# A recommendation tower on one core: the dots of each sample by themselves, in a quarter of TensorE's columns

## The chip, the cores and the metric

The kernel runs on one core of one Trainium2 chip. The metric is the device time of one execution in microseconds. Three runs of the kernel before gave a median of 415.16 us (414.57 to 415.28).

## The reference

2048 samples. Each has a vector of 128 dense features and 26 ids, one for each of 26 tables with rows of 128 numbers (1000 to 125000 rows). The 27 vectors of a sample are multiplied with each other, all pairs, and the 351 products of different vectors go with the dense features into three layers:

```python
e = jnp.stack([tbl_0[ids[:, 0]], ..., tbl_25[ids[:, 25]]], axis=1)
combined = jnp.concatenate([dense[:, None, :], e], axis=1)
interactions = jnp.einsum('bfd,bgd->bfg', combined, combined)
z = interactions[:, iu, ju]                      # pairs i < j of 27
h = jnp.concatenate([z, dense], axis=1)          # 479
h = jnp.maximum(h @ W_top1 + b_top1, 0.0)        # 512
h = jnp.maximum(h @ W_top2 + b_top2, 0.0)        # 256
y = h @ W_top3                                   # 1
```

All is in float32.

## The kernel before

The batch is cut into 16 tiles of 128 samples, and two tiles make a pair: 8 pairs, u = 0 to 7. The kernel is a pipeline over pairs, in phases. In phase u TensorE brings in the features of pair u + 1 and multiplies the features of pair u, in 8 steps (k), with the layers of earlier pairs in between. The order of the work is written out by hand in `phase`, and every engine walks the same list and serves its own items. The items are:

- `pick` (line 373): a feature from a small table, by a product of the table with a one-hot matrix that VectorE makes from the ids (line 576, eight instructions for a pick). 16 matmuls with 128 columns of weights and 256 columns moving; table and one-hot are cut in a high and a low part. Nine picks a phase, twelve in the first two.
- `turn` (line 387): 3 or 4 features that POOL has gathered from the large tables (line 353, one indirect DMA for each feature and tile) are transposed, 128 columns each. Ten turns a phase, 34 transposes.
- `dots` (line 401): the products of 32 samples. Four samples lie side by side, 4 x 27 = 108 columns, and are multiplied with themselves, so that PSUM gets 108 x 108 products; the four blocks of 27 x 27 on the diagonal are wanted, the rest is not. A step k has 8 such matmuls. The trace shows two records for each, since float32 goes in two passes. They go to one of two pairs of banks of `ps_g`, by k % 2.
- `mlp1` (line 421), `mlp2` (line 434), `mlp3` (line 442): the three layers. The last has one column of weights (`ones`), 256 columns moving, and two passes.

ScalarE and VectorE copy what TensorE has written: ScalarE all features (lines 491 and 502) and the results of the layers, and the two take turns with the dots, ScalarE the even steps (line 515), VectorE the odd ones (line 596). As the blocks lie on partitions 0, 27, 54 and 81, and an instruction's partitions start at a multiple of 32, a step takes five copies, listed in `PIECES`, into two planes of `zs`. The copies turn (q, g) into (g, q), where q is the place of the four samples in the step.

From `zs` SP stores a tile to a scratch in HBM, four DMAs (line 279), and reads it back transposed as input of the first layer (lines 300 and 303). VectorE splits it into high and low (lines 617 to 625). A step's wait for its copies is `dots_moved[k % 2]`: with two buffers the dots of step k need the copies of step k - 2.

The queues: each of the five engines works through its own list in order. TensorE's queue holds the matmuls with their weight loads, ScalarE's also issues the loads of ids and dense features, SP's all loads of tables and weights and the way of z through HBM.

Of the kernel before, what the change touches and what calls it, by code (L numbers as in the profile page):

```python
# [12 lines left out]
P = 128  # L13
NT = 26
NF = NT + 1
# [6 lines left out]
S = 4  # L22
Q = P // S
TPP = 2
CW = TPP * P
STEPS = 8
H = STEPS // TPP
GQ = TPP * Q // STEPS
TG = 4
NK = (NF - 1) // 2  # L30
ROW = NF - 1
# [3 lines left out]
XR = 5  # L35
DN = 3


PLANES = 2
PIECES = [(0, 0, NF), (1, 0, 2 * NF), (2, 32, 64), (2, 64, 3 * NF), (3, 64, 4 * NF)]  # L40

LOADS = [(0, 112), (112, 125)]
OH_HALVES = [(0, -(-OH // 2)), (-(-OH // 2), OH)]
# [75 lines left out]
def dlrm_tower(nc, dense, dense_cols, ids, ids_rows, ids_rows_extra, gathered, picked, w1_pairs, w1_dense, b1, w2, b2, w3, z_dram,  # L119
# [38 lines left out]
    with ExitStack() as ctx:  # L158
        def sb(name, shape, dt=F32):
            return ctx.enter_context(nc.sbuf_tensor(name, shape, dt))  # L160

        def psum(name, shape):
            return ctx.enter_context(nc.psum_tensor(name, shape, F32))

        def sem(name):
            return ctx.enter_context(nc.semaphore(name))
# [16 lines left out]
        onehot = sb("onehot", [P, VC, CW], F32R)  # L183
        xt = sb("xt", [P, 2, CW, NF])
        dn = sb("dn", [P, DN, CW])
        zs = sb("zs", [P, 2, PLANES, NF, Q])
        w2_sb = sb("w2_sb", [P, M1, N2])
        w3_sb = sb("w3_sb", [P, M2])
        b1_sb = sb("b1_sb", [P, M1])
# [30 lines left out]
        zd = z_dram.rearrange("r s q -> (r s q)")[0:2 * ZR * P].rearrange("(i r s q) -> i r s q", i=2, s=S, q=Q)  # L220

        ps_t = psum("ps_t", [P, 2, TG * P])
        ps_g = psum("ps_g", [P, 2, GQ, P])
        ps_m = psum("ps_m", [P, 2, 2 * CW])

        ident_zeroed = sem("ident_zeroed")
# [17 lines left out]
        onehot_used = sem("onehot_used")  # L244
        tp_ready = sem("tp_ready")
        tp_moved = sem("tp_moved")
        dots_ready = sem("dots_ready")
        dots_moved = [sem(f"dots_moved{i}") for i in range(2)]
        z_stored = [sem(f"z_stored{i}") for i in range(2)]
# [14 lines left out]
        @block.sync  # L264
        def _(sp):
            def load_table(k):
                for first, end in LOADS:
                    sp.dma_start(raws[k][first:end], picked[k].rearrange("(p c) d -> p (c d)", c=VC)[first:end])\
                        .then_inc(raw_loaded[k], 16)

            def store_z(t):

                sp.wait_ge(dots_moved[0], (t + 1) * (H // 2))
                sp.wait_ge(dots_moved[1], (t + 1) * (H // 2))

                if t >= 2:
                    sp.wait_ge(zt_loaded[t % 2], (t // 2) * 16 * (KT + 1))
                for s in range(S):
                    sp.dma_start(zd[t % 2, 0:NF * ROW, s].rearrange("(f g) q -> f g q", f=NF),  # L279
                                 zs[NF * s:NF * s + NF, t % 2, s % PLANES, 0:ROW, :])\  # L280
                        .then_inc(z_stored[t % 2], 16)

            def load_z(t):

                u, tl = divmod(t, TPP)
                if u == 0 and tl == 0:

                    sp.wait_ge(tp_ready, place["pick", EARLY - 1, OH + 2] + 1)
                elif tl == 0 and u == NP - 2:

                    sp.wait_ge(tp_ready, place["pick", NP - 1, 1] + 1)
                elif tl == 0 and u < NP - 2:
                    sp.wait_ge(mlp_ready, layer_place["mlp1", u - 1, M1 - 1] + 1)
                sp.wait_ge(z_stored[t % 2], (t // 2 + 1) * 16 * S)
                lines = zd[t % 2].rearrange("r s q -> r (s q)")
                for k in range(KT):
                    n = min(FPK, ROW - FPK * k)
                    first = FPK * k * NF + 1
                    rows = lines[first:first + n * NF].rearrange("(f g) b -> f g b", f=n)[:, 0:NK]
                    sp.dma_start(zt[u][0:n * NK, k, tl * P:(tl + 1) * P], rows).then_inc(zt_loaded[tl], 16)  # L300
                n = ROW - FPK * (KT - 1)
                rows = lines[ROW * ROW + ROW - NK:ROW * ROW + ROW]
                sp.dma_start(zt[u][n * NK:(n + 1) * NK, KT - 1, tl * P:(tl + 1) * P], rows).then_inc(zt_loaded[tl], 16)

            def store_y(u):

                sp.wait_ge(mlp_moved, layer_place["mlp3", u, 0] + 1)
                sp.dma_start(out[u * CW:(u + 1) * CW].rearrange("(o b) -> o b", o=1), y_sb[:, u % 2]).then_inc(y_stored[u % 2], 16)

            for k in range(OH + EXTRA):  # L310
                load_table(k)
            sp.dma_start(w2_sb[:], w2.rearrange("(k p) n -> p k n", p=P)).then_inc(weights_loaded, 16)
            with nc.allow_non_contiguous_dma(reason="a few hundred words, once"):
                sp.dma_start(w3_sb[:], w3.rearrange("(k p) o -> p (k o)", p=P)).then_inc(weights_loaded, 16)
                sp.dma_start(b1_sb[:], b1.rearrange("(k p) -> p k", p=P)).then_inc(weights_loaded, 16)
                sp.dma_start(b2_sb[:], b2.rearrange("(k p) -> p k", p=P)).then_inc(weights_loaded, 16)

            sp.wait_ge(tp_ready, max(place["pick", EARLY - 1, OH], place["pick", EARLY - 1, OH + 1]) + 1)
            sp.dma_start(w1_raw[0:KP, 0:KT], w1_pairs.rearrange("(k p) n -> p k n", k=KT)).then_inc(w1_loaded, 16)
            sp.dma_start(w1_raw[:, KT], w1_dense).then_inc(w1_loaded, 16)  # L320
            for t in range(TILES - TPP):
                u, tl = divmod(t, TPP)
                store_z(t)
                if tl == 0 and u >= 2:
                    store_y(u - 2)
                load_z(t)
            for t in (TILES - 2, TILES - 1):
                store_z(t)
                load_z(t)
            store_y(NP - 3)  # L330
            store_y(NP - 2)
            store_y(NP - 1)
            for stored in y_stored:
                sp.wait_ge(stored, NP // 2 * 16)
# [24 lines left out]
        def _(pe):  # L359
# [30 lines left out]
            def dots(u, k):  # L390

                if k % H == 0:
                    pe.wait_ge(tp_moved, last_of[u, k // H] + 1)
                if k == 0:
                    pe.wait_ge(dense_moved, u + 1)

                if u or k >= 2:
                    pe.wait_ge(dots_moved[k % 2], u * H + k // 2)
                for q in range(GQ):
                    four = xt[:, u % 2, (k * GQ + q) * S:(k * GQ + q + 1) * S, :].rearrange("p s f -> p (s f)")  # L400
                    mm = nc.tensor.matmul(ps_g[0:S * NF, k % 2, q, 0:S * NF], four, four, start=True, stop=True)  # L401
                mm.then_inc(dots_ready, 1)

            def mlp1(u):
# [40 lines left out]
            pe.wait_ge(ident_ready, 1)  # L445
            pe.wait_ge(ones_ready, 1)
            serve = {"pick": pick, "turn": turn, "dots": dots, "mlp1": mlp1, "mlp2": mlp2, "mlp3": mlp3}
            for work in program:
                if work[0] in serve:
# [3 lines left out]
        def _(act):  # L453
# [51 lines left out]
            def move_dots(u, k):  # L505

                act.wait_ge(dots_ready, u * STEPS + k + 1)
                tl, g = divmod(k, H)
                t = u * TPP + tl
                if g == 0 and t >= 2:  # L510

                    act.wait_ge(z_stored[t % 2], (t // 2) * 16 * S)
                for s, first, end in PIECES:
                    rows = slice(first, end)
                    last = nc.scalar.copy(zs[rows, t % 2, s % PLANES, :, g * GQ:(g + 1) * GQ],  # L515
                                          ps_g[rows, k % 2, :, s * NF:(s + 1) * NF].rearrange("p q g -> p g q"))
                last.then_inc(dots_moved[0], 1)

            def move_w1():
                act.wait_ge(w1_loaded, 32)  # L520
# [38 lines left out]
        def _(dve):  # L559
# [26 lines left out]
            def move_dots(u, k):  # L586

                dve.wait_ge(dots_ready, u * STEPS + k + 1)
                tl, g = divmod(k, H)
                t = u * TPP + tl  # L590
                if g == 1 and t >= 2:

                    dve.wait_ge(z_stored[t % 2], (t // 2) * 16 * S)
                for s, first, end in PIECES:
                    rows = slice(first, end)
                    last = nc.vector.tensor_copy(zs[rows, t % 2, s % PLANES, :, g * GQ:(g + 1) * GQ],  # L596
                                                 ps_g[rows, k % 2, :, s * NF:(s + 1) * NF]
                                                 .rearrange("p q g -> p g q"))
                last.then_inc(dots_moved[1], 1)

            def split_w1():
                dve.wait_ge(w1_high_ready, 1)
# [37 lines left out]
            def next_onehot(v, k):  # L640
                pn = pick_place["pick", v, k] + 1
                if pn < len(picks):
                    make_onehot(*picks[pn][1:])

            dve.wait_ge(row_id_ready, 1)
            make_onehot(0, 0)
            serve = {"table": split_table, "pick": next_onehot, "dots": move_dots, "w1": split_w1, "split": split_zt,
                     "weigh": weigh_h2}
            for work in program:
# [62 lines left out]
```

## Time and profile before

| | |
|---|---|
| median of three runs | 415.16 us |
| the profiled execution | 414.27 us |
| its span, first to last instruction | 412.4 us |
| mean granted TensorE clock | 0.988 |
| TensorE busy | 371.6 us, 3060 matmul records |
| weight loads busy | 353.4 us |
| VectorE busy | 287.6 us |
| ScalarE busy | 179.2 us |
| POOL busy | 250.0 us |

The records of TensorE overlap: a matmul's record lasts longer than its distance to the next one, as they are pipelined. So the time that one costs in a stream is read from the distance of starts, or from the length of a whole piece, not from its mean duration. PE is TensorE, PEld its weight loads, DVE VectorE, ACT ScalarE. A phase in the steady part takes 44.4 us.

### The profile page before, as it was taken

Reading aid. Unit: us, or ns where it says so; the run is one execution under the profiler, and the core shown is the slowest. Engines: PE = TensorE matmul, PEld = TensorE weight load, DVE = VectorE, ACT = ScalarE, POOL = GpSimd, SP = SyncE. Lnnn points to the kernel's source line nnn. Section 1 sums busy time; section 2 is a strip of 40 time slices with the busy share of each in tenths; the row PEclk is TensorE's granted clock in tenths of the full one; section 3 lists DMA queues with packets and bytes.
Section 4 is the critical chain, followed back from the end, with each engine's and each line's share of the span. In section 5 each row is a group of like instructions: output and inputs, shape, how many; then the busy total and the mean of one; then the engine's idle time right before and its main releaser. Section 6 shows DMA issues by size and latency. Waiting matters only on the chain.

```text
span 412.4 us, 8207 instructions
## 1 busy us (share of the span) xinstructions
PE 371.6 (90%) x3060; PEld 353.4 (86%) x3060; DVE 287.6 (70%) x846; ACT 179.2 (43%) x393; POOL 250.0 (61%) x268
## 2 busy tenths in 40 slices
PE   0687689995999999999999999999999999996996
PEld 0575579995999989999999899999999999996985
DVE  1899998886788287946895588738893789845120
ACT  2435444344444345525453454445543445443232
POOL 3877777772577667776777677776777677300000
PEclk9989999998899999999999999999999999999999
DMA  8999425161435243533434252634362343223300
GB/s 234 292 275 285 125 60 148 52 164 42 107 82 150 64 119 94 145 78 108 105 102 112 79 132 70 152 85 114 89 151 70 110 104 81 57 36 61 63 1 1
DMA packets 67963, 45.35 MB, mean 110 GB/s; under 512 B 52193, under 2 KB 59481, under 8 KB 67924
## 3 DMA queue, kind: packets, MB, share of 16 engines
q1 hardware_dynamic: 55716, 16.29, 18.4%
q0 software_dynamic: 8320, 17.06, 15.2%
q10 hardware_dynamic: 3888, 11.49, 8.9%
q8 instruction: 24, 0.39, 0.4%
q14 instruction: 15, 0.12, 0.1%
HBM read 39.05 MB, written 5.76 MB: 109 GB/s over the span
## 4 chain that ended last, share of the span: by engine, by line
PE 79%; DVE 11%; issue 3%; DMA 3%; ACT 2%; SPq 1%; ACTq 0%; DVEq 0%
PE ps_t L373 32%; PE ps_g L401 21%; PE ps_m L421 11%; DVE onehot L576 9%; PE ps_m L434 7%; PE ps_t L387 6%; DMA ids_b<-in_ids_rows 2%; PE ps_m L442 1%; DMA z_scratch<-zs 1%; DVE zs L596 1%; SPq L279 1%; SPq L300 1%; ACT xt L491 0%; DVE table_lo L584 0%; DMA arrived<-z_scratch 0%
## 5 line engine op out<-in xcount | busy, mean ns | idle before, releaser
L353 POOL DMA_INDIRECT x<-in_tbl,idx x260 | 249.2, 958 | 104.1 <-issue 73.0
L576 DVE TENSOR_SCALAR onehot<-ids_b,row_id 125x256 fp32r<-125x256 int32 x576 | 178.9, 380 | 66.7 <-PE ps_t L373 57.0
L373 PE MATMUL ps_t<-onehot,table_lo 125*128 125x256 f32 x576 | 151.6, 300 | 30.0 <-DVE onehot L576 16.7
L373 PEld LDWEIGHTS ps_t<-onehot,table_lo 125*128 125x128 f32 x576 | 112.1, 195 | 37.3 <-issue 24.9
L373 PE MATMUL ps_t<-onehot,table_hi 125*128 125x256 f32 x576 | 143.8, 286 | 0.0
L373 PEld LDWEIGHTS ps_t<-onehot,table_hi 125*128 125x128 f32 x576 | 112.5, 195 | 0.0
L401 PE MATMUL ps_g<-xt 128*108 128x108 f32 x1024 | 108.3, 260 | 3.6 <-DVE zs L596 3.6
L401 PEld LDWEIGHTS ps_g<-xt 128*108 128x108 f32 x1024 | 103.8, 176 | 4.3 <-DVE zs L596 4.3
L491 ACT COPY xt<-ps_t 128x256 f32<-128x256 f32 x78 | 52.5, 674 | 115.1 <-PE ps_t L373 115.1
L596 DVE COPY zs<-ps_g 27x216 f32<-27x216 f32 (+4 forms) x160 | 54.8, 371 | 23.6 <-PE ps_g L401 22.3
L515 ACT COPY zs<-ps_g 27x216 f32<-27x216 f32 (+4 forms) x160 | 46.6, 328 | 30.4 <-PE ps_g L401 28.8
L502 ACT COPY xt<-ps_t 128x384 f32<-128x384 f32 (+1 forms) x76 | 48.9, 644 | 14.4 <-PE ps_t L387 14.4
L387 PE MATMUL ps_t<-ident,x 128*128 128x128 f32 x260 | 41.5, 275 | 0.0
L387 PEld LDWEIGHTS ps_t<-ident,x 128*128 128x128 f32 x260 | 30.6, 142 | 2.7 <-issue 2.2
L529 ACT ACTIVATE h<-ps_m,b_sb 128x256 f32<-128x256 f32 x32 | 15.2, 475 | 40.7 <-PE ps_m L421 40.7
L434 PE MATMUL ps_m<-h,w_sb 128*128 128x256 f32 x128 | 29.1, 381 | 0.1
L421 PE MATMUL ps_m<-zt_hi,w_lo 117*128 117x256 f32 x96 | 27.6, 287 | 0.0
L421 PE MATMUL ps_m<-zt_hi,w_hi 117*128 117x256 f32 x96 | 27.1, 283 | 0.0
L434 PEld LDWEIGHTS ps_m<-h,w_sb 128*128 128x128 f32 x128 | 23.7, 190 | 4.0 <-ACT h L529 1.1
L421 PE MATMUL ps_m<-zt_lo,w_hi 117*128 117x256 f32 x96 | 27.1, 282 | 0.0
L421 PEld LDWEIGHTS ps_m<-zt_hi,w_lo 117*128 117x128 f32 x96 | 18.2, 190 | 0.0
L421 PEld LDWEIGHTS ps_m<-zt_lo,w_hi 117*128 117x128 f32 x96 | 18.2, 190 | 0.0
(50 smaller groups left out, 203.7 us busy)
## 6 DMA issues: line engine op xcount, KB each, us to landing
z_scratch<-zs SPq DMA_DIRECT2D x64, 87.8 KB
arrived<-in_tbl SPq DMA_DIRECT2D x12, 448.0 KB
ids_b<-in_ids_rows ACTq DMA_DIRECT2D x8, 640.0 KB
x<-in_tbl,idx POOLq DMA_INDIRECT x260
ids_b<-in_ids_rows ACTq DMA_DIRECT2D x8, 512.0 KB, 3.6
arrived<-z_scratch SPq DMA_DIRECT2D x32, 58.5 KB
dn<-in_dense_cols ACTq DMA_DIRECT2D x8, 128.0 KB, 2.1
arrived<-z_scratch SPq DMA_DIRECT2D x16, 52.0 KB
```

The lines of the kernel that those rows point to most:

```text
L353: pool.indirect_dma_start(x[:, n % XR, i, :], None, table, bass.IndirectOffsetOnAxis(ap=idx[:, v * TPP + tl, f:f + 1], axis=0))\
L373: mm = nc.tensor.matmul(ps_t[:, n % 2, 0:CW], tables[k][part][:, c * D:(c + 1) * D], onehot[0:VP, c, :], start=(c == 0 and part == 1), sto ...
L387: mm = nc.tensor.transpose(ps_t[:, n % 2, i * P:(i + 1) * P], x[:, g % XR, i, :], ident[:])
L401: mm = nc.tensor.matmul(ps_g[0:S * NF, k % 2, q, 0:S * NF], four, four, start=True, stop=True)
L421: mm = nc.tensor.matmul(bank_of_layer(u, "mlp1", m), w1_hl[w][0:rows, k, m * P:(m + 1) * P], cols, start=((k, w, z) == products[0]), stop= ...
L434: mm = nc.tensor.matmul(bank_of_layer(u, "mlp2", m), w2_sb[:, k, m * P:(m + 1) * P], h1[:, k, :], start=(k == 0), stop=(k == M1 - 1))
L491: nc.scalar.copy(xt[:, v % 2, :, feature], ps_t[:, n % 2, 0:CW]).then_inc(tp_moved, 1)
L502: nc.scalar.copy(xt[:, v % 2, tl * P:(tl + 1) * P, first:first + count], ps_t[:, n % 2, 0:count * P].rearrange("p (f b) -> p b f", f=count ...
L515: last = nc.scalar.copy(zs[rows, t % 2, s % PLANES, :, g * GQ:(g + 1) * GQ], ps_g[rows, k % 2, :, s * NF:(s + 1) * NF].rearrange("p q g -> ...
L529: nc.scalar.activation(h1[:, m, :], bank_of_layer(u, "mlp1", m), ACT.Relu, bias=b1_sb[:, m:m + 1]).then_inc(mlp_moved, 1)
L576: last = nc.vector.tensor_scalar(onehot[0:VP, c, :], ids_k, row_id[0:VP, c:c + 1], None, ALU.is_equal)
L596: last = nc.vector.tensor_copy(zs[rows, t % 2, s % PLANES, :, g * GQ:(g + 1) * GQ], ps_g[rows, k % 2, :, s * NF:(s + 1) * NF] .rearrange(" ...
```

## The change

Each sample's dots are taken by themselves: 27 columns of weights, 27 columns moving, 32 matmuls a step instead of 8. Sample s of four writes to the partitions from 32 s on, and all of a step lies in one bank, product q of it in columns 27 q to 27 q + 26. `ps_g` now has four buffers of one bank each in place of two of two banks, so a step waits for the copy of step k - 4. One copy a step moves all 128 partitions, 216 elements in each. As partitions 27 to 31 of each quarter are never written by a matmul, VectorE clears `ps_g` once at the start, and the first dots wait for that. `zs` has one plane. SP's stores read from partitions 32 s instead of 27 s.

```diff
-PLANES = 2
-PIECES = [(0, 0, NF), (1, 0, 2 * NF), (2, 32, 64), (2, 64, 3 * NF), (3, 64, 4 * NF)]
+COLS = 32
+DG = 4
...
-        zs = sb("zs", [P, 2, PLANES, NF, Q])
+        zs = sb("zs", [P, 2, NF, Q])
...
-        ps_g = psum("ps_g", [P, 2, GQ, P])
+        ps_g = psum("ps_g", [P, DG, TG * P])
...
-                                 zs[NF * s:NF * s + NF, t % 2, s % PLANES, 0:ROW, :])\
+                                 zs[COLS * s:COLS * s + NF, t % 2, 0:ROW, :])\
...
-                if u or k >= 2:
-                    pe.wait_ge(dots_moved[k % 2], u * H + k // 2)
+                    if u == 0:
+
+                        pe.wait_ge(ps_g_zeroed, 1)
+                if u * STEPS + k >= DG:
+
+                    pe.wait_ge(dots_moved[k % 2], (u * STEPS + k - DG) // 2 + 1)
                 for q in range(GQ):
-                    four = xt[:, u % 2, (k * GQ + q) * S:(k * GQ + q + 1) * S, :].rearrange("p s f -> p (s f)")
-                    mm = nc.tensor.matmul(ps_g[0:S * NF, k % 2, q, 0:S * NF], four, four, start=True, stop=True)
+                    for s in range(S):
+                        one = xt[:, u % 2, (k * GQ + q) * S + s, :]
+                        mm = nc.tensor.matmul(ps_g[COLS * s:COLS * s + NF, k % DG, q * NF:(q + 1) * NF], one, one,
+                                              start=True, stop=True)
...
-                for s, first, end in PIECES:
-                    rows = slice(first, end)
-                    last = nc.scalar.copy(zs[rows, t % 2, s % PLANES, :, g * GQ:(g + 1) * GQ],
-                                          ps_g[rows, k % 2, :, s * NF:(s + 1) * NF].rearrange("p q g -> p g q"))
-                last.then_inc(dots_moved[0], 1)
+                nc.scalar.copy(zs[:, t % 2, :, g * GQ:(g + 1) * GQ],
+                               ps_g[:, k % DG, 0:GQ * NF].rearrange("p (q g) -> p g q", q=GQ)).then_inc(dots_moved[0], 1)
...
+            nc.vector.memset(ps_g[:], 0.0).then_inc(ps_g_zeroed, 1)
             dve.wait_ge(row_id_ready, 1)
             make_onehot(0, 0)
```

VectorE's copies change in the same way.

## Rows read from the trace of the kernel before

**Rows 1.** The page's first part: busy us, share of the span, instructions.

```profile
PE 371.6 (90%) x3060; PEld 353.4 (86%) x3060; DVE 287.6 (70%) x846; ACT 179.2 (43%) x393; POOL 250.0 (61%) x268
```

**Rows 2.** The page's chain that ended last, by engine, by line.

```profile
PE 79%; DVE 11%; issue 3%; DMA 3%; ACT 2%; SPq 1%; ACTq 0%; DVEq 0%
PE ps_t L373 32%; PE ps_g L401 21%; PE ps_m L421 11%; DVE onehot L576 9%; PE ps_m L434 7%; PE ps_t L387 6%; DMA ids_b<-in_ids_rows 2%; PE ps_m L442 1%; DMA z_scratch<-zs 1%; DVE zs L596 1%; SPq L279 1%; SPq L300 1%; ACT xt L491 0%; DVE table_lo L584 0%; DMA arrived<-z_scratch 0%
```

**Rows 3.** Stretches: start:end, length, busy us (count) by engine, clock, DMA.

```profile
60.50:105.00 44.50, 38.02 (x317) 36.77 (x316) 35.91 (x109) 18.97 (x42) 26.90 (x29) 0.94 0.35 96
...
240.60:285.00 44.40, 43.72 (x374) 42.00 (x373) 32.01 (x99) 20.37 (x47) 32.37 (x35) 1.00 0.42 105
...
329.30:380.00 50.70, 46.67 (x429) 44.77 (x428) 36.53 (x111) 22.72 (x60) 19.40 (x21) 1.00 0.33 68
```

**Rows 4.** POOL in one phase: a gather (start, us), and its waits (total, times, longest).

```profile
155.22 0.94 POOL L353 DMA_INDIRECT x<-in_tbl,idx  x1 [0.30 <-issue]
POOL x L353 <- PE ps_t L387: 2.3, 2, 2.0
```

**Rows 5.** Groups of the page: count, busy us, mean ns, idle before and releaser.

```profile
L401 PE MATMUL ps_g<-xt 128*108 128x108 f32 x1024 | 108.3, 260 | 3.6 <-DVE zs L596 3.6
...
L596 DVE COPY zs<-ps_g 27x216 f32<-27x216 f32 (+4 forms) x160 | 54.8, 371 | 23.6 <-PE ps_g L401 22.3
...
L515 ACT COPY zs<-ps_g 27x216 f32<-27x216 f32 (+4 forms) x160 | 46.6, 328 | 30.4 <-PE ps_g L401 28.8
```

**Rows 6.** The chain within one phase: start, us, what, instructions.

```profile
168.86 0.44 PE ps_t L387 x4
169.30 1.52 PE ps_g L401 x16
170.82 1.90 PE ps_t L373 x16
```

**Rows 7.** Timeline around lines 442 and 434: start, us, engine, line, instructions.

```profile
152.36 0.48 DVE L637 SCALAR_TENSOR_TENSOR h2w<-h,w_sb,h2w 128x256 f32<-128x256 f32 x1
...
152.06 0.60 PE L387 MATMUL ps_t<-ident,x 128*128 128x128 f32 x4
...
156.28 0.28 PE L373 MATMUL ps_t<-onehot,table_hi 125*128 125x256 f32 x1
156.48 0.59 PE L442 MATMUL ps_m<-h2w,ones 128*1 128x256 f32 x2
157.01 0.66 PE L387 MATMUL ps_t<-ident,x 128*128 128x128 f32 x4
...
156.48 0.09 PEld L442 LDWEIGHTS ps_m<-h2w,ones 128*1 128x1 f32 x2
...
385.11 3.62 PE L434 MATMUL ps_m<-h,w_sb 128*128 128x256 f32 x16
```

**Rows 8.** Timeline of a pick after waits: its first load and matmul, and those of its second half.

```profile
154.15 0.19 PEld L373 LDWEIGHTS ps_t<-onehot,table_lo 125*128 125x128 f32 x1
154.18 0.36 PE L373 MATMUL ps_t<-onehot,table_lo 125*128 125x256 f32 x1
...
155.34 0.19 PEld L373 LDWEIGHTS ps_t<-onehot,table_lo 125*128 125x128 f32 x1 [0.18 <-DVE onehot L576]
155.34 0.39 PE L373 MATMUL ps_t<-onehot,table_lo 125*128 125x256 f32 x1
```

**Rows 9.** Waits of the whole span: us in total, times, longest.

```profile
PE ps_t L373 <- DVE onehot L576: 20.3, 19, 4.7
```

**Rows 10.** VectorE's wait at the start, and its split of w1.

```profile
DVE onehot L576 <- DMA ids_b<-in_ids_rows: 9.0, 1, 9.0
...
97.00 1.76 DVE L603 TENSOR_TENSOR w_lo<-arrived,w_hi 117x1536 fp32r<-117x1536 f32 x1 [2.50 <-ACT w_hi L521]
```

**Rows 11.** Timeline of the end: the last dots, and the last read back.

```profile
377.78 1.77 PE L401 MATMUL ps_g<-xt 128*108 128x108 f32 x16 [3.04 <-DVE zs L596]
...
392.69 0.56 DVE L620 CAST table_hi<-arrived 117x768 fp32r<-117x768 f32 x1 [2.66 <-DMA arrived<-z_scratch]
```

More of the change, by code:

```diff
@@ L246, in dlrm_tower @@
         tp_moved = sem("tp_moved")
+        ps_g_zeroed = sem("ps_g_zeroed")
         dots_ready = sem("dots_ready")
@@ L593, in move_dots @@
                     dve.wait_ge(z_stored[t % 2], (t // 2) * 16 * S)
[L594 to L599, printed above, removed]
+                nc.vector.tensor_copy(zs[:, t % 2, :, g * GQ:(g + 1) * GQ],
+                                      ps_g[:, k % DG, 0:GQ * NF].rearrange("p (q g) -> p g q", q=GQ))\
+                    .then_inc(dots_moved[1], 1)
             def split_w1():
```

## The prediction

> **What bounds the kernel now.** I read the page's first part, then its chain of waits, then the trace in stretches, then single steps.
>
> TensorE is busy 90% of the span, its weight loads 86%, VectorE 70%, POOL 61%, ScalarE 43% [rows 1]. The chain that ended last is 79% TensorE and 11% VectorE, and line 401, the dots, is 21% of the span in it [rows 2]. So the end is set by the order of TensorE's work, and the dots are a fifth of that. In the regular stretches, one phase of 44.4 us each, TensorE is busy 43.7 us at full clock and waits 0.7 us; VectorE has 32.0 us of work, ScalarE 20.4 [rows 3]. There is almost nothing left to win there by serving TensorE sooner, and a microsecond added to TensorE comes out at the end. The earlier stretch (60.5 to 105 us) has 6.5 us without TensorE work, and the last one before the perceptrons 4.0.
>
> POOL is a second bound close behind. It issues a gather each 1.24 us (0.94 and 0.30 before it); a regular phase has 34 of them (17 features by two tiles), 42.2 us of its 44.4, and it waits only 2.3 us for TensorE's transposes [rows 4]. However fast TensorE becomes, a phase can't fall below about 42.2 us.
>
> **Part 1: the matmuls.** The dots have 1024 matmul records in 64 steps, 16 a step: 8 products of 128x108 by 128x108, two passes each. In the chain a step is a piece of 1.52 us, so a load with its matmul takes 0.095 us [rows 5, 6].
>
> After the change a step has 32 products, 64 pairs of load and matmul, each with 27 columns for both. Its time is 64 times the new pitch, which no row shows. From below: if pitch went purely with columns, 27/108 of 0.095, that is 0.024 us, and 1.52 us a step: no gain at all, since four times as many pairs stand against a quarter of the columns. (A gain needs the quarters side by side; that is a rival.) From above, first: a line through two rows. Four transposes of 128 columns take 0.44 us, 0.110 each [rows 6]; so 20 columns cost 0.015, and 27 columns would take 0.095 - 81 x 0.00075 = 0.034 us. From above, second: how fast TensorE's queue is fed (the slow rival). I take 0.030 us, between the proportional value and the line and nearer to the line, which comes from two rows. That is 64 x 0.030 = 1.92 us, 0.40 more than now, and x 64 steps = +26 us. The ends: 0.024 gives +1 us, 0.034 gives 2.18 us a step, +42 us.
>
> By the Trainium skill, "TensorE: Matmul & The Clock Gate", section "Wait — 56ns, not 53.3ns?", the start-to-start of matmuls never drops below about 25 ns however few columns they have. By that floor alone a step would be at least 64 x 0.025 = 1.6 us and it would cost 64 x 0.08 = 5 us in all, not 26. No row of this trace has so small a matmul in a stream.
>
> **Part 2: going into 32 columns and out again.** One place of the trace already does this: line 442, one column of weights, two passes. The last matmul of the pick before starts at 156.28, the first of line 442 at 156.48: 0.20 us, where picks run 0.12 apart [rows 6, 7], though its input h2w was there since 152.84. So going in costs 0.08. The two of line 442 (256 columns, four bytes) should take 2 x 0.216 = 0.43, the pitch of line 434, (3.62 - 0.38)/15; the next transposes start 0.53 after them: 0.10 more; and those four last 0.66 instead of 0.60 because the first one waits for its load: 0.06 more [rows 7]. Together 0.24 us for in and out. The dots stand between a turn and a pick in nearly every step, both with 128 columns, so I charge this at all 64: +15 us. Ends: nothing, if the row's delay belongs to something else there (0), and 0.4 us a step if loading the 128 columns of the pick stands free as well (+26 us).
>
> **Part 3: the copies.** The five copies a step out of PSUM (371 ns each on VectorE, 328 on ScalarE, whatever their partitions, all of 216 elements) become one of 128 partitions with the same 216 elements [rows 5]. I take 0.37 and 0.33 us. VectorE loses 32 x 1.37 = 44 us of work, ScalarE 32 x 1.15 = 37. Almost all of that lies beside TensorE. What can come back is TensorE's waits for VectorE: 20.3 us for the one-hots and 3.6 for the dots' copies [rows 5, 9], of which 0.7 a phase is in the five regular phases (3.5), 3.04 is at 377.78, where the last dots wait for a copy that stood behind the split on VectorE [rows 11], and the remainder is mainly before 60 us, where no dots are, or at 95 to 100 us, where VectorE waits for ScalarE's rounding of w1 (2.5 us) and then splits it [rows 10]; that wait ends as before but for one ScalarE copy of dots ahead of it (1.2). I take 7 us back: 3 of the 3.5, 3 at the end, 1 at w1. Ends: 0 and 14.
>
> **Part 4: the rest.** Four banks instead of two let the dots run two steps further ahead of the copies; their gain is in the 3.04 above. The added waits are the first dots' for the clearing of the banks, and one constant later in the count. The clearing is one VectorE instruction over 2048 elements in a partition; by the split of 1536 elements at 1.76 us [rows 10] some 2.3 us. It is queued before the first one-hot, which waits for its indices until 9.0 us [rows 10], so it is free; without that cover it would cost its 2.3. The stores from zs have as many DMAs and bytes as before, from other partitions; SP's store, read back and split of a tile lie beside 8 steps of TensorE, and in the last stretch VectorE waits for the read 2.66 us while TensorE works [rows 11]: nothing on the path. POOL only gets more slack.
>
> **The sum**, against the profiled execution (414.27 us, span 412.4, so 1.9 outside; the median of the runs, 415.16, is 0.9 above it): 412.4 + 26 + 15 - 7 = 446.4 of span, 448.3 for the execution, and 449 for a median.
>
> **The rivals.**
>
> *Side by side (faster).* The four samples of a product go to four quarters of the columns in turn. If the array works on several quarters at once, the 1.52 us of the proportional bound are shared: 0.8 us a step two abreast, 0.4 four abreast, and 0.24 for the switches. For it speaks that in line 442 load, matmul and second load start within 0.01 us of each other [rows 7], so queued instructions can follow closely. Against it: the two passes of a sample share a quarter, and the feed below. TensorE would drop under POOL, and POOL would set the phases: five phases x 2 = 10, the last phase, behind which no gathers are left, 8 x 0.6 = 5, the two early ones 2, and 3 of part 3: 20 us, about 395. It decides once a pair takes under 0.020 us. Chance 0.17. The Trainium skill states this rule, "TensorE: Matmul & The Clock Gate", section "Part 3: Packing small matmuls — row/col tiling": matmuls in different column groups run concurrently.
>
> *The feed (much slower).* After a wait the first load of a pick starts at 154.15 and its matmul at 154.18; where both were already queued (155.34) they start together [rows 8]. That is 0.03 us for one instruction, if it is the pace at which TensorE's queue fills. Now it hides: a pair of a pick takes 0.12, its feeding 0.06, so a pick of 16 pairs lets the queue get (1.92 - 0.96)/0.03 = 32 instructions ahead. The new step has 128 instructions, against 32: 96 x 0.03 = 2.9 us of array time, +1.35 a step, with the switches +1.6, x 64 = 101, less 7 plus 1: 510 us. From 0.015 us an instruction upward it decides over the columns. Chance 0.25. A weaker form of it lies between this and the forecast.
>
> *Every change of quarter drains.* If what part 2 prices happened at each of the 32 changes of quarter and not only at the step's ends, 32 x 0.08 = 2.6 us more a step, 166 us in all: about 610. Against it: the array stays in one division of columns. Chance 0.05.
>
> *It costs nothing.* Pitch 0.024 and no cost of switching, with the 7 us coming back: 409. Chance 0.06, within it 0.02 for within 0.2% (what a measurement of this kernel can't tell from no change).
>
> **How the numbers follow.** Forecast 449 (pitch 0.024 to 0.034): 0.47; side by side 0.17; feed 0.25; drains 0.05; nothing 0.06. Faster 0.17 + 0.04 = 0.21, same 0.02, slower 0.77. The range leaves out the drains and most of the side-by-side case: 404 to 515. The likeliest case's own range is 424 (pitch 0.024, the switches, 7 back: 415 + 1 + 15 - 7) to 483 (0.034, 26 for the switches, nothing back: 415 + 42 + 26).
>
> **What would show it.** The mean distance of two weight loads of the dots line (0.030 us; under 0.020 side by side, 0.045 the feed). A step's piece in the chain: 1.9 us, not 1.5. The start of the first dots matmul after the last transpose, and of the first pick matmul after the last dots: 0.20 and 0.2 or more instead of 0.11 and 0.10. VectorE's busy time near 246 us and ScalarE's near 142. POOL's waits for transposes grow in the slow cases and vanish in the fast one. A granted clock below full in the phases would make every number here too small.

## The result: 396 us, 4.6% faster, where 449 was forecast

The changed kernel takes 396.19 us, the median of four runs (394.54 to 397.47), against 415.2 (414.57 to 415.28). The ratio is 0.954, with a 95% interval of 0.950 to 0.958. Its profiled execution took 394.54 us with a span of 392.7, against 414.27 and 412.4. The first part of its page, to be laid beside [rows 1], with the granted clock in 40 slices:

```profile
PE 335.8 (86%) x6132; PEld 303.6 (77%) x6132; DVE 247.0 (63%) x719; ACT 144.6 (37%) x265; POOL 252.6 (64%) x268
...
PEclk9999999998999999999998999999989999975999
```

TensorE has twice the records and 35.8 us less work, where the forecast had given it more; VectorE lost 40.6 us and ScalarE 34.6. The span fell by only 19.7. So two questions stand: why did TensorE's work shrink, and where did the other 16 us of it go?

The page's chain of waits (shares of the span by engine, then by line) and its groups of the dots and of the copies, for [rows 2] and [rows 5]:

```profile
PE 44%; POOL 27%; issue 14%; DVE 10%; DMA 3%; ACT 2%; ACTq 0%; DVEq 0%
POOL x L353 27%; PE ps_t L373 19%; DVE onehot L579 9%; PE ps_m L427 8%; PE ps_g L406 8%; PE ps_m L440 5%; PE ps_t L387 4%; DMA ids_b<-in_ids_rows 2%; DMA x<-in_tbl,idx 1%; ACT xt L497 1%; PE ps_m L448 1%; DVE table_lo L587 1%; ACT w_hi L524 0%; ACT table_hi L481 0%; DVE w_lo L606 0%
...
L406 PE MATMUL ps_g<-xt 128*27 128x27 f32 x4096 | 56.0, 196 | 9.9 <-issue 9.0
...
L406 PEld LDWEIGHTS ps_g<-xt 128*27 128x27 f32 x4096 | 46.2, 107 | 23.1 <-issue 21.0
...
L597 DVE COPY zs<-ps_g 128x216 f32<-128x216 f32 x32 | 12.1, 377 | 18.8 <-PE ps_g L406 17.6
...
L519 ACT COPY zs<-ps_g 128x216 f32<-128x216 f32 x32 | 10.9, 340 | 31.6 <-PE ps_g L406 29.4
```

Before, the chain held no POOL at all; now the gathers of line 353 are its largest line, and TensorE fell from 79% to 44%. The dots shrank from 108.3 us of TensorE to 56.0. POOL's own work is new in the chain, and "issue", time in which nothing shown was waited for, grew from 3% to 14%. The trace's chain is gathers, one after another, from 146 to 284 us, each with the 0.30 us of "issue" ahead of it that [rows 4] show; most of the growth is that.

One step of the dots, in the timeline (start, us, engine, line, instructions):

```profile
193.20 0.49 PE L387 MATMUL ps_t<-ident,x 128*128 128x128 f32 x3
...
193.62 0.63 PEld L406 LDWEIGHTS ps_g<-xt 128*27 128x27 f32 x64 [0.17 <-issue]
193.62 0.74 PE L406 MATMUL ps_g<-xt 128*27 128x27 f32 x64
...
194.29 0.55 PE L387 MATMUL ps_t<-ident,x 128*128 128x128 f32 x3
```

A group lasts from its first start to its last end, so the pitch is its length less one load, over the number of gaps: (0.63 - 0.105)/63 = 0.0083 us. Each load alone lasts 0.105, so by their records some twelve are in flight at once. From the first dot to the next transpose there are 0.67 us, against the 1.52 of [rows 6]. This is the step that the side-by-side rival priced: 0.4 for the stream and 0.24 for the switches. The stream measures 64 x 0.0083 = 0.53 of the 0.67.

The stretches (start:end, length, busy us and count by engine, clock, DMA share, GB/s), for [rows 3]: three phases in a row and all that follows the last gather:

```profile
185.80:230.60 44.80, 40.74 (x757) 36.96 (x756) 26.57 (x83) 16.14 (x31) 34.13 (x36) 0.96 0.42 107
230.60:273.20 42.60, 38.94 (x758) 35.44 (x758) 26.74 (x81) 16.13 (x31) 32.23 (x35) 1.00 0.43 111
273.20:316.60 43.40, 40.08 (x757) 36.57 (x756) 27.50 (x85) 16.16 (x31) 33.03 (x35) 0.96 0.41 106
339.70:392.70 53.00, 41.58 (x794) 37.09 (x792) 8.85 (x22) 12.60 (x28) 0.93 (x1) 0.87 0.19 35
```

A phase holds 4.8 us less TensorE work than the 43.72 of [rows 3], and is not 4.8 us shorter: the middle one takes 42.6 us, which is what 34 gathers cost by [rows 4], 42.2 us. POOL's and TensorE's waits within that middle phase (in total, times, longest), then the piece of the chain that follows its last gather, at 283.70:

```profile
POOL x L353 <- issue: 10.7, 35, 0.3
PE ps_t L387 <- DMA x<-in_tbl,idx: 2.8, 1, 2.8
...
284.01 5.50 DMA x<-in_tbl,idx
```

Only POOL's own 0.3 us between two gathers are left; the 2.3 us for TensorE's transposes of [rows 4] are gone. POOL works without a stop, and TensorE goes at its pace: once in each of the three phases it waits for the rows of a gather, 3.2, 2.8 and 2.4 us. From 289.6 us on the chain is mainly TensorE's again. The first and the third stretch are longer than 34 gathers. In the third the granted clock was 0.61 from 289.6 to 294.0 us, behind the wait, and in the first 0.74 from 203 to 207, also behind its wait. The last gather now ends 14.2 us earlier (339.7 instead of 353.9), and what follows it takes 53.0 us instead of 58.5: 14.2 + 5.5 = 19.7, the whole difference of the spans.

That last stretch isn't as good as it looks. TensorE's dots in it:

```profile
342.95 0.92 PE L406 MATMUL ps_g<-xt 128*27 128x27 f32 x87
345.17 1.56 PE L406 MATMUL ps_g<-xt 128*27 128x27 f32 x128 [1.30 <-issue]
349.17 1.74 PE L406 MATMUL ps_g<-xt 128*27 128x27 f32 x128 [2.44 <-issue]
353.16 1.76 PE L406 MATMUL ps_g<-xt 128*27 128x27 f32 x128 [2.25 <-issue]
357.16 0.71 PE L406 MATMUL ps_g<-xt 128*27 128x27 f32 x41 [2.25 <-issue]
...
358.18 0.42 PE L427 MATMUL ps_m<-zt_lo,w_hi 117*128 117x256 f32 x1
358.40 0.42 PE L427 MATMUL ps_m<-zt_hi,w_hi 117*128 117x256 f32 x1
```

No picks are left to stand between the steps, and the dots come in bursts of 128 pairs, one burst each 4.0 us, with pauses of 2.3 us that wait for nothing in the program. The perceptron's matmuls behind them start 0.22 us apart, not the 0.12 of the picks. The granted clock, 0.87 over the stretch, is at the lower of its two levels there, 1.2 GHz:

```profile
357.90:361.00 3.10, 3.10 (x15) 3.10 (x16) 0.38 (x1) 0.23 (x1) 0.00 (x0) 0.50 0.14 21
```

It had been full up to 347 us and fell in the pause from 346.73 to 349.17 us. Two pieces of the chain have the same 48 matmuls, the first behind the pauses, the second later:

```profile
357.87 7.72 PE ps_m L427 x48
365.60 3.45 PE ps_m L440 x16
369.05 5.68 PE ps_m L427 x48
```

### The profile page after: what moved, and what is told of

Same layout as the page of the kernel before. It is cut to its first block, busy times and chain, and to the rows that moved or that the text cites. A ratio compares the mean times of both kernels' runs of the same rounds, so it can differ in the third digit from the quotient of the medians.

```text
span 392.7 us, 14096 instructions
## 1 busy us (share of the span) xinstructions
PE 335.8 (86%) x6132; PEld 303.6 (77%) x6132; DVE 247.0 (63%) x719; ACT 144.6 (37%) x265; POOL 252.6 (64%) x268
## 4 chain that ended last, share of the span: by engine, by line
PE 44%; POOL 27%; issue 14%; DVE 10%; DMA 3%; ACT 2%; ACTq 0%; DVEq 0%
POOL x L353 27%; PE ps_t L373 19%; DVE onehot L579 9%; PE ps_m L427 8%; PE ps_g L406 8%; PE ps_m L440 5%; PE ps_t L387 4%; DMA ids_b<-in_ids_rows 2%; DMA x<-in_tbl,idx 1%; ACT xt L497 1%; PE ps_m L448 1%; DVE table_lo L587 1%; ACT w_hi L524 0%; ACT table_hi L481 0%; DVE w_lo L606 0%
## 5 line engine op out<-in xcount | busy, mean ns | idle before, releaser
L353 POOL DMA_INDIRECT x<-in_tbl,idx x260 | 251.8, 968 | 87.3 <-issue 77.8
L579 DVE TENSOR_SCALAR onehot<-ids_b,row_id 125x256 fp32r<-125x256 int32 x576 | 182.0, 386 | 88.4 <-PE ps_t L373 83.0
L406 PE MATMUL ps_g<-xt 128*27 128x27 f32 x4096 | 56.0, 196 | 9.9 <-issue 9.0
L406 PEld LDWEIGHTS ps_g<-xt 128*27 128x27 f32 x4096 | 46.2, 107 | 23.1 <-issue 21.0
L532 ACT ACTIVATE h<-ps_m,b_sb 128x256 f32<-128x256 f32 x32 | 15.2, 476 | 42.2 <-PE ps_m L427 42.2
L427 PE MATMUL ps_m<-zt_hi,w_lo 117*128 117x256 f32 x96 | 29.9, 312 | 0.0
L427 PE MATMUL ps_m<-zt_hi,w_hi 117*128 117x256 f32 x96 | 29.0, 302 | 0.0
L597 DVE COPY zs<-ps_g 128x216 f32<-128x216 f32 x32 | 12.1, 377 | 18.8 <-PE ps_g L406 17.6
L519 ACT COPY zs<-ps_g 128x216 f32<-128x216 f32 x32 | 10.9, 340 | 31.6 <-PE ps_g L406 29.4
L427 PEld LDWEIGHTS ps_m<-zt_hi,w_lo 117*128 117x128 f32 x96 | 20.3, 212 | 0.3
L427 PEld LDWEIGHTS ps_m<-zt_lo,w_hi 117*128 117x128 f32 x96 | 20.5, 213 | 0.0
## 6 DMA issues: line engine op xcount, KB each, us to landing
arrived<-z_scratch SPq DMA_DIRECT2D x32, 58.5 KB
```

The lines of the kernel that those rows point to most:

```text
L353: pool.indirect_dma_start(x[:, n % XR, i, :], None, table, bass.IndirectOffsetOnAxis(ap=idx[:, v * TPP + tl, f:f + 1], axis=0))\
L406: mm = nc.tensor.matmul(ps_g[COLS * s:COLS * s + NF, k % DG, q * NF:(q + 1) * NF], one, one, start=True, stop=True)
L427: mm = nc.tensor.matmul(bank_of_layer(u, "mlp1", m), w1_hl[w][0:rows, k, m * P:(m + 1) * P], cols, start=((k, w, z) == products[0]), stop= ...
L519: nc.scalar.copy(zs[:, t % 2, :, g * GQ:(g + 1) * GQ], ps_g[:, k % DG, 0:GQ * NF].rearrange("p (q g) -> p g q", q=GQ)).then_inc(dots_moved ...
L532: nc.scalar.activation(h1[:, m, :], bank_of_layer(u, "mlp1", m), ACT.Relu, bias=b1_sb[:, m:m + 1]).then_inc(mlp_moved, 1)
L579: last = nc.vector.tensor_scalar(onehot[0:VP, c, :], ids_k, row_id[0:VP, c:c + 1], None, ALU.is_equal)
```

## Experiments

The theory after the comparison has three parts. *Abreast*: products in different quarters of the columns run side by side, which makes a pair 8 ns. *POOL*: its gathers are the bound of the phases, so much of that gain is not seen. *Supply*: the last stretch lost some microseconds to pauses in the supply of instructions. The rivals: to the first, that a narrow matmul is simply short, wherever it stands, or that the gain came from fewer copies; to the second, that feeding TensorE, or the switches in and out of 32 columns, holds the phases up; to the third, that the pauses belong to a store or to a PSUM bank. Ratios are to the kernel before on the same chip, whose median was 414.7 to 414.8 us.

### One quarter for all samples

```diff
-mm = nc.tensor.matmul(ps_g[COLS * s:COLS * s + NF, k % DG, q * NF:(q + 1) * NF], one, one,
+mm = nc.tensor.matmul(ps_g[0:NF, k % DG, q * NF:(q + 1) * NF], one, one,
```

> The kernel after, but all four samples of a product write to the first quarter (partitions 0 to 26), so that the results of three of four samples are lost. Same number of instructions, same columns. Theory A (the quarters work side by side, and the 7 ns from pair to pair of the kernel after is a quarter of one quarter's pitch): the pitch goes to 4 x 7 = 28 ns, a step to about 1.8 us plus the switches, TensorE sets the phases again and the time is about 440 us, what the prediction had. Theory B (a small matmul is simply cheap wherever it writes): pitch stays 7 ns, time 396 us.

433.36 us, ratio 1.045 (1.043 to 1.047). The same instructions of the same shapes are 37 us slower when they all go to one quarter. Loads of a step, in its timeline; then pieces of its chain:

```profile
223.15 1.83 PEld L406 LDWEIGHTS ps_g<-xt 128*27 128x27 f32 x64 [0.17 <-issue]
```

```profile
210.00 1.87 PE ps_g L406 x64
211.87 2.08 PE ps_t L373 x16
...
384.33 14.19 PE ps_g L406 x512
```

The pitch is (1.83 - 0.105)/63 = 0.027 us, the chain is TensorE again, and the pick behind the dots lasts 2.08 where the chain of before had 1.90. So it is shown that narrow instructions alone don't do it; they have to run abreast. This is also the kernel that the forecast of 449 in truth priced; 0.0026 us less for each of 4096 pairs are 11 of the 16 us between it and the measurement. The last piece is the last phase's dots: 1024 instructions in 14.2 us, with no pause among them. The changed kernel, with its 8 ns a pair, takes 14.9 us for them, pauses included.

### Two quarters

```diff
-ps_g[COLS * s:COLS * s + NF, ...
+ps_g[COLS * (s % 2):COLS * (s % 2) + NF, ...
```

> The kernel after with the four samples on two quarters in turn (results of two of four samples are lost). Theory A: pitch 14 ns, a step 0.9 us plus the switches; POOL still sets the regular phases, so the time stays within 4 us of the kernel after, 396 to 400 us. Theory B: nothing changes at all in the steps.

395.97 us, ratio 0.955 (0.953 to 0.957): the same as with four. The loads of a step, and one burst of the last phase, in its timeline:

```profile
221.36 0.96 PEld L406 LDWEIGHTS ps_g<-xt 128*27 128x27 f32 x64 [0.17 <-issue]
...
353.19 1.95 PE L406 MATMUL ps_g<-xt 128*27 128x27 f32 x128 [1.78 <-issue]
```

That is 0.0136 us a pair: 27, 14 and 8 ns with one, two and four quarters. TensorE has 12 us more work than with four (347.7 against 335.8 us busy) and the time is equal; in the phases something else sets the end. In the last phase the dots come in the same bursts of 128 pairs, 3.45 to 3.72 us from start to start, and take 13.6 us in all. So the last phase's 1024 instructions take 14.2, 13.6 and 14.9 us with one, two and four quarters, where 512 pairs at 27, 14 and 8 ns are 14.0, 7.0 and 4.3: with two and four, the columns aren't the limit there.

### The kernel before, with one copy a step

The dots stay 128x108; only the copies out of PSUM become one of 108 partitions.

```diff
-PLANES = 2
-PIECES = [(0, 0, NF), (1, 0, 2 * NF), (2, 32, 64), (2, 64, 3 * NF), (3, 64, 4 * NF)]
+PLANES = 1
+PIECES = [(0, 0, 4 * NF)]
```

> The kernel before with its wide matmuls and two buffers, but one copy of the dots a step instead of five (the blocks off the first one are lost) and one plane. It shows what the shorter copies are worth alone. The prediction's part 3 says 7 us (0 to 14) faster than before: 408 us. If most of the gain of the change came from the copies and not from the matmuls, it would be near 396 us.

406.76 us, ratio 0.983 (0.979 to 0.986). The copies alone are worth 7.9 us by the medians, 7.2 (5.7 to 8.7) by the ratio; part 3 had said 7. Of the change's 19 us some 11 are what the matmuls added to that, the two further banks of `ps_g` included. Those weren't tried alone; in this kernel TensorE still waits 1.7 us, once, for a copy of dots. A phase of it, for the next comparison:

```profile
197.30:241.10 43.80, 43.22 (x374) 41.83 (x374) 27.05 (x85) 15.92 (x31) 32.75 (x34) 1.00 0.39 106
```

And the same stretch of the kernel with one quarter:

```profile
208.80:256.50 47.70, 47.16 (x757) 44.33 (x756) 26.24 (x83) 15.88 (x31) 32.82 (x35) 1.00 0.37 99
```

Both have one copy a step and full clock, and TensorE is busy nearly throughout. The difference, 3.9 us over 8 steps, is 0.49 us a step. The stream accounts for 64 x 0.0274 - 1.52 = 0.23, which leaves 0.26 for going into 32 columns and out; part 2 had said 0.24.

### Fewer gathers

From the fourth pair on, each group of POOL's queue issues two gathers only.

```diff
+gathers = [groups_of(g[0])[g[2]][1] if g[0] < 3 else 2 for g in groups]
-for i in range(count):
+for i in range(gathers[n]):
```

> The kernel after, with only two gathers for each group of three or four features from pair 3 on (20 of 34 in a phase; old rows stay in their place), transposes as before. Theory C (POOL's gathers, 1.25 us each, set the regular phases of the kernel after): phases go from 42.9 us to TensorE's own work, about 39.5 us, and the time falls by 5 x 3.4 = 17 us to some 379 us. Theory D (TensorE, its feed and the reduced clock set them): no change, 396 us.

380.06 us, ratio 0.916 (0.913 to 0.919). One phase of it, and POOL's waits over the whole span:

```profile
184.90:224.40 39.50, 38.84 (x757) 35.53 (x756) 24.84 (x83) 16.00 (x31) 19.24 (x21) 1.00 0.38 97
```

```profile
POOL x L354 <- PE ps_t L388: 75.0, 26, 9.5
```

TensorE's 38.84 us of work, which had stood in 42.6, now stand in 39.5, and POOL waits 75 us for transposes, where it had waited 5.4. So the gathers held back 16 us (396.19 less 380.06). With them out of the way a phase is TensorE's work, switches and all; neither the feed nor the switches had left a hole of their own in it. Fewer gathers are also less to transfer, and TensorE's waits for their rows are gone too; the edit doesn't part the two. That POOL's issuing is the limit rests on the unbroken chain of gathers.

### The samples' loop outside

The two loops of a step exchanged: eight products in quarter 0, then eight in quarter 1, and so on.

```diff
-for q in range(GQ):
-    for s in range(S):
+for s in range(S):
+    for q in range(GQ):
```

> The kernel after with the two loops of a step exchanged: eight matmuls of the first quarter, then eight of the second, and so on, so that neighbours in the queue share a quarter. If quarters work side by side only when neighbouring instructions name different ones, the pitch is 28 ns, a step 1.8 us, and the time about 440 us as with one quarter. If the queue is reordered far enough to overlap them anyway, nothing changes: 396 us.

419.69 us, ratio 1.011 (1.007 to 1.015), slower than the kernel before. Its loads:

```profile
220.41 1.59 PEld L406 LDWEIGHTS ps_g<-xt 128*27 128x27 f32 x64 [0.17 <-issue]
```

A pair takes 0.0236 us. All four quarters are used, but most neighbours in the queue share one, and little overlaps. For no overlap at all 440 had been expected, and one quarter took 433.4; 3.8 ns less for each of 4096 pairs are 16 us, and the two runs lie 14 apart. Why it is 24 ns and not 27 stays open. The order of the loops decides: with the loops this way round a speed-up of 4.6% becomes a loss of 1.1%.

### The last phase with wide dots

In the last phase alone the dots are 128x108 again.

```diff
+if u == NP - 1:
+    for q in range(GQ):
+        four = xt[:, u % 2, (k * GQ + q) * S:(k * GQ + q + 1) * S, :].rearrange("p s f -> p (s f)")
+        mm = nc.tensor.matmul(ps_g[0:S * NF, k % DG, (q % 4) * P:(q % 4) * P + S * NF], four, four,
+                              start=True, stop=True)
+    mm.then_inc(dots_ready, 1)
+    return
```

> The kernel after, but the last phase takes the wide matmuls of the kernel before (108 columns, 16 records a step instead of 64 pairs; most of its results are lost), copies as after. Theory E (the pauses of 2.3 us after every 128 pairs in the last phase are the wait for the next 256 instructions): no such pause, no half clock there; the four dots-only steps take 1.5 us each, and the time is 2 to 6 us shorter than the kernel after, about 392 us. Theory F (the pauses are VectorE's late copies or the split): they stay, and the time rises by the longer matmuls, to about 400 us.

390.03 us, ratio 0.940 (0.936 to 0.943): 6.2 us less than the changed kernel, with dots that each cost four times the columns. Two pieces of its chain:

```profile
343.91 12.16 PE ps_g L406 x128
356.07 5.73 PE ps_m L434 x48
```

One unbroken run of 12.2 us instead of 14.9 with pauses, and the 48 matmuls behind it take 5.73, not 7.72. PSUM banks, stores and copies are as in the changed kernel, so the pauses are not those of a store or a bank. With the run of two quarters, whose 1024 instructions have the same bursts, what is left is how many instructions the dots are. The two rows explain 2.7 + 2.0 of the 6.2 us.

The pages list the packets in which instructions come (packets, MB, share), here for the changed kernel and for this one:

```profile
q8 instruction: 48, 0.79, 0.9%
...
q8 instruction: 45, 0.74, 0.8%
```

TensorE has two records, a load and a matmul, for each of 6132 and 5748 pairs. Divided by 256 that is 47.9 and 44.9. The kernel before (3060 pairs, 23.9) has 24 packets, two halves (4084 pairs, 31.9) have 32. So a packet holds 256 of TensorE's instructions, and a burst of 128 pairs is as long as one packet. When a packet arrives the traces don't show; that each pause is the wait for one is the reading that fits all of this.

### Two halves

Two samples in one product of 54 columns, and two halves of the partitions instead of four quarters: 32 pairs a step, and two copies.

```diff
-COLS = 32
+COLS = 64
-    one = xt[:, u % 2, (k * GQ + q) * S + s, :]
+    first = (k * GQ + q) * S + 2 * h
+    two = xt[:, u % 2, first:first + 2, :].rearrange("p s f -> p (s f)")
+    mm = nc.tensor.matmul(ps_g[COLS * h:COLS * h + 2 * NF, k % DG, q * 2 * NF:(q + 1) * 2 * NF], two, two,
```

> Two samples side by side in 54 columns, two such products in the two halves of the columns: 32 pairs of load and matmul a step instead of 64, two copies a step. All results are there. If the pitch follows columns over the number of groups abreast, it is (54/27) x 28 / 2 = 28 ns, a step 0.9 us, twice the 0.45 of the quarters, hidden under POOL in the phases. With 64 instructions a step the pauses of the last phase (theory E) shrink to almost none. Together: 388 to 393 us, faster than the kernel after. If theory E is wrong: 396 to 400 us.

394.03 us (392.89 to 395.55), ratio 0.949 (0.945 to 0.953), 1 us above the range that was expected. Timeline, a step and the last phase:

```profile
224.60 0.88 PEld L408 LDWEIGHTS ps_g<-xt 128*54 128x54 f32 x32 [0.17 <-issue]
...
345.57 6.61 PE L408 MATMUL ps_g<-xt 128*54 128x54 f32 x256
...
374.59 0.56 DVE L625 CAST table_hi<-arrived 117x768 fp32r<-117x768 f32 x1 [11.74 <-DMA arrived<-z_scratch]
```

The last phase's dots now take 6.6 us without a pause. But they finish so early that TensorE comes to the last perceptron before its input is back: the chain at the end runs through SP's three stores and reads. TensorE's wait, and pieces of the chain:

```profile
PE ps_m L429 <- DVE table_lo L630: 4.9, 1, 4.9
...
348.38 4.32 DMA z_scratch<-zs
358.12 3.32 DMA z_scratch<-zs
366.86 3.36 DMA z_scratch<-zs
376.41 8.03 PE ps_m L429 x48
```

TensorE waits 4.9 us there, and its matmuls behind the wait have a mean granted clock of 0.71 (8.03 us for the 48). Most of what the dots gave was given back. The interval of the ratio overlaps the changed kernel's, so a gain over it isn't settled.

### The last perceptron's work among the dots

In the changed kernel, two perceptron parts of an earlier pair are moved from behind the last phase into it, one to its step 1, one to its step 5.

```diff
+if u == pairs - 1 and k == 1:
+    works.append(("mlp1", u - 2))
+if u == pairs - 1 and k == 5:
+    works.append(("mlp2", u - 2))
...
-    return [("mlp1", u - 2), ("mlp2", u - 2), ("weigh", u - 2), ("mlp1", u - 1), ("mlp3", u - 2), ("mlp2", u - 1),
+    return [("weigh", u - 2), ("mlp1", u - 1), ("mlp3", u - 2), ("mlp2", u - 1),
```

> The kernel after with the first and second layer of pair 5 moved from behind the last phase to its steps 1 and 5. By theory E their 128 instructions run for 9 us while the next dots' instructions come in, and hide two to four pauses of 2.3 us: 388 to 392 us. Against it: the layers no longer fill the wait for the last tile's way through HBM behind the dots; then the gain is given back there, 396 us.

393.61 us (390.67 to 393.67), ratio 0.946 (0.941 to 0.950). Timeline, and the end of the chain:

```profile
343.99 0.92 PE L410 MATMUL ps_g<-xt 128*27 128x27 f32 x87
...
346.63 0.54 PE L410 MATMUL ps_g<-xt 128*27 128x27 f32 x41 [1.72 <-issue]
...
376.25 7.49 PE ps_m L431 x48
```

The perceptron's matmuls fill a part of the pauses, but one of 1.72 us is left right there. And something is given back as with two halves, which had been named against it: the chain at the end now runs through SP's stores and reads, TensorE waits 3.1 us for the last one, and the 48 matmuls behind take 7.49 us. It is 2.6 us better than the changed kernel by the medians, but the intervals of the ratios overlap: not settled, and less than was expected.

### Two halves, with the last stores ahead of the reads

SP's queue at the end: store 13, store 14, read 13, read 14, store 15, read 15, where each read had stood ahead of the next store.

```diff
-for t in (TILES - 2, TILES - 1):
-    store_z(t)
-    load_z(t)
+store_z(TILES - 3)
+store_z(TILES - 2)
+load_z(TILES - 3)
+load_z(TILES - 2)
+store_z(TILES - 1)
+load_z(TILES - 1)
```

> The halves kernel (two samples in 54 columns), and SP stores tile 14 before it reads tile 13 back, and reads tile 14 before it stores tile 15, where it had store, read, store, read, store, read. In the halves kernel the chain of the end runs over SP: three round trips of 8.8 us through HBM, and TensorE waits 4.9 us for the split of the last pair with its clock at half after it. Theory G (that order of the round trips is what took the gain of the missing pauses back): the last split comes some 3 us sooner, the half clock goes, and the time is 388 to 390 us, 4 to 6 below the halves kernel. Rival: HBM's latency is paid all the same, or the earlier store collides with the read; 393 to 395 us.

389.85 us (388.4 to 391.96), ratio 0.940 (0.935 to 0.944). The chain at its end, and the wait that is left there:

```profile
375.34 5.97 PE ps_m L432 x48
```

```profile
PE ps_m L432 <- DVE table_lo L633: 1.7, 1, 1.7
```

The wait for the last read is 1.7 us instead of 4.9, and the matmuls behind it have the full clock (1.00). It beats both kernels: 25 us under the one before, 6.3 under the changed one.

### Four quarters, with the same order of stores

The edit of SP's queue alone, on the changed kernel.

> The kernel after with the same new order of SP's stores and reads at the end, and nothing else. There TensorE's chain with its pauses sets the end and the last split comes before TensorE asks for it, so theory G says no change: 395 to 397 us. If it gains as much as with the halves, the round trips were on the path there too.

395.53 us (392.93 to 396.56), ratio 0.953 (0.949 to 0.958): no change. The chain's end of the changed kernel has no store or read in it, since TensorE is later there than the last read. So the order of the stores is worth something only once the pauses are gone.

## Why the prediction was wrong

**What bounds the kernel.** Right for the kernel before, TensorE's order first and POOL right behind it at 42.2 us a phase. That second bound is where the changed kernel ended, from 146 to 284 us: its middle phase takes 42.6.

**Part 1: the step that failed.** The pitch was put at 0.030 us between 0.024 and 0.034; it measured 0.0083. The lower end was called "from below", but it was the proportional share of columns with the four quarters taken one after another, and so no bound at all: the diff sends neighbouring products to different quarters, and a true lower end was a quarter of it, 0.006. With all products in one quarter the same instructions do take 0.027, inside the range given. The mechanism that the sum left out stood in the prediction as a rival at 0.17 and 395 us, with its decision point (a pair under 0.020) and its step (0.64; measured 0.67). The fault is the choice. Nothing in the profile spoke for serial quarters. What was held against running abreast was the feed, and that the two passes of a sample share a quarter; but from one quarter to four the pitch fell from 27.4 to 8.3 ns all the same. By the Trainium skill, "TensorE: Matmul & The Clock Gate", section "Part 3: Packing small matmuls — row/col tiling", matmuls in different column groups run concurrently; one, two and four quarters at 27, 14 and 8 ns agree with it. The floor of 25 ns from start to start, by the section "Wait — 56ns, not 53.3ns?" of the same page, agrees with the 27 ns of one quarter, but not with two or four, and there the measurement decides.

**Part 2 held.** 0.24 us a step for going into 32 columns and out; 0.26 by the phases with one quarter. In the changed kernel the dots start 0.20 us after the last transpose, as the prediction named it, not 0.11 (the three end at 193.69 and one lasts 0.27, so the last starts at 193.42, and the dots at 193.62).

**Part 3 held.** 7 us from the copies; 7.2 to 7.9 alone. VectorE's busy time was put at 246 and ScalarE's at 142; they are 247.0 and 144.6.

**Part 4 held as far as the runs tell.** The clearing of the banks took 1.77 us from 1.2 us on, where 2.3 had been reckoned; the first dots start at 59.4, and nothing waited for it. The "nothing on the path" of SP's stores was true for the changed kernel, and false once the last phase's dots had no pauses (two halves, then the order of stores: 4.2 us).

**The feed.** Its 0.03 us for an instruction was read from one load and its matmul after a wait, and isn't the pace at which a short stream is fed: pairs of two instructions follow each other in 0.0083 us. But a limit on instructions exists: in the last phase 256 of them take 3.45 to 4.0 us, 0.0135 to 0.0156 us for one, and the rival had put the point from which it decides at 0.015. A middle phase has 1516 matmuls and loads in 42.6 us, 0.028 us for one, so there is room there. It shows mainly in the last phase, where the narrow dots follow each other with nothing between, and cost about 6 us there. The rival had charged 101.

**The size of the rival was right partly by luck.** It took 10 us for the five regular phases, 5 for the last, 2 for the early ones and 3 of part 3. (Its 0.6 a step for the last phase is less than the 1.52 - 0.64 = 0.88 that its own step of four abreast gives.) Measured are 14.2 us up to the last gather and 5.5 after it. It had not foreseen the pauses, which took the last phase's gain down from what 0.0083 us a pair would give: 512 pairs are 4.3 us, and they took 14.9.

## What to carry to other kernels

Price products that go to different column groups as running abreast, and put neighbours in the queue into different groups; grouped by quarter, the same instructions lost all of it. When the bounding engine's work shrinks, first ask which engine's sum over a phase comes next (34 gathers of 1.24 us): it caps the gain, here at 19 us for 35.8 us less work. Don't split further than that next bound pays for: twice the instructions bought nothing over two halves, and a long unbroken run of tiny ones starves, and here the work behind it ran at the lower clock for a while. When such a run has been shortened, look at what the end waits for next; here it was the way of the last products through HBM, and storing one tile before the read of the one ahead of it was worth 4.2 us.

## What the hardware did that was not expected

- A pair of load and matmul (27 columns each, four bytes) each 8.3 ns with four quarters, 13.6 with two, 27.4 with one, 23.6 with four quarters taken eight products at a time; 24.2 ns for 54 columns in two halves ((0.88 - 0.13)/31).
- Bursts of 256 instructions, one in 4.0 us, with pauses of 2.25 to 2.44 us and the lower clock behind them. Instructions come in packets of 256, about 16 KB each (0.79 MB in 48). That a pause is the wait for a packet was only argued. With two halves 512 instructions of the last phase went by in 6.6 us without a pause, 0.0129 us for one; whether part of them had come ahead, during the picks, no run shows.
- 1024 instructions in a row took 13.6 us with two quarters and 14.9 with four, though a pair alone takes 14 and 8 ns.
- The pick behind narrow dots lasts 2.08 us in the chain instead of 1.90, part of the price of a switch.
